# Four key buffers, shared normalising, one counting product a group, and edge groups of two chunks in rings of fourteen and eight

**Profile.** The page is one execution under the profiler, slowest core; times in us unless marked ns, Lnnn a source line. Parts: engine busy times, 40 slices in busy tenths (PEclk is TensorE's granted clock), DMA queues, the critical chain, the costliest instruction groups (busy, mean ns, idle before and its releaser), DMA issues.

```text
span 2061.8 us, 35409 instructions
## 1 busy us (share of the span) xinstructions
PE 1287.9 (62%) x6700; PEld 835.2 (41%) x6701; DVE 891.8 (43%) x3290; ACT 514.7 (25%) x1337; POOL 947.1 (46%) x987
## 2 busy tenths in 40 slices
PE   2555774344344354666767686777777778778886
PEld 1333442111112122344535354454544555456675
DVE  4432331222222333445444455454655555557443
ACT  3621210011111111213222233232323333334222
POOL 5835556656665545345444444444453334421100
PEclk9998996565565666778777787798988877989998
DMA  7262227322322223233333333333333333332342
GB/s 213 92 199 65 77 75 248 97 77 86 91 86 75 85 74 110 82 118 107 121 93 114 117 115 92 111 110 122 112 123 105 107 104 97 120 98 89 110 121 70
DMA packets 134347, 222.11 MB, mean 108 GB/s; under 512 B 29076, under 2 KB 79339, under 8 KB 134234
## 3 DMA queue, kind: packets, MB, share of 16 engines
q0 software_dynamic: 42800, 115.65, 18.8%
q1 hardware_dynamic: 72852, 96.19, 14.8%
q10 hardware_dynamic: 18582, 9.23, 1.7%
HBM read 187.88 MB, written 34.81 MB: 108 GB/s over the span
## 4 chain that ended last, share of the span: by engine, by line
issue 29%; PE 24%; DVE 19%; another core or an unknown queue 13%; DVEq 6%; POOL 4%; ACT 2%; ACTq 1%; DMA 1%; SPq 0%; POOLq 0%
PE pA L857 7%; DVE shared L1307 4%; PE pY L947 3%; POOL shared L465 3%; PE pH L958 3%; PE pH L836 3%; DVEq L1263 2%; PE pX L925 1%; DVEq L1251 1%; DVE onehot L1255 1%; ACTq L660 1%; PE pQ L829 1%; PE pX L921 1%; PE pT L829 1%
## 5 line engine op out<-in xcount | busy, mean ns | idle before, releaser
L547 POOL DMA_INDIRECT shared<-table,idx x784 | 767.5, 979 | 543.4 <-issue 265.9
L857 PE MATMUL pA<-shared,onehot 128*128 x976 | 382.2, 485 | 390.8 <-issue 257.0
L857 PEld LDWEIGHTS pA<-shared,onehot 128*128 x976 | 112.1, 115 | 628.7 <-issue 587.8
L1255 DVE TENSOR_TENSOR onehot<-tile_iota,dst_t 128x512 f32 x244 | 160.7, 693 | 195.8 <-remote 76.7
L947 PE MATMUL pY<-w2s,shared 128*128 x832 | 210.5, 402 | 55.4 <-issue 37.4
L500 POOL DMA_INDIRECT rows<-rows_sb,row_at x49 | 49.8, 1017 | 384.6 <-issue 384.6
L958 PE MATMUL pH<-shared 128*128 128x128 f32 x1664 | 208.8, 285 | 9.3 <-issue 9.2
L958 PEld LDWEIGHTS pH<-shared 128*128 128x128 f32 x1664 | 198.1, 198 | 28.1 <-issue 28.1
L947 PEld LDWEIGHTS pY<-w2s,shared 128*128 128x128 f32 x832 | 160.7, 200 | 90.9 <-issue 70.5
L860 PE MATMUL pD<-c,onehot 128*128 128x1 f16 x976 | 183.2, 188 | 0.0
L667 ACT ACTIVATE shared<-pA,rdeg 128x256 f32<-128x256 f32 x49 | 23.2, 473 | 619.9 <-DVE rdeg L1320 313.6
(11 more groups left out here) (260 smaller groups left out, 1853.0 us busy)
## 6 DMA issues: line engine op xcount, KB each, us to landing
shared<-in_L_ffn_w_dram SPq DMA_DIRECT2D x104, 512.0 KB
shared<-table,idx POOLq DMA_INDIRECT x784
w2s<-in_L_ffn_w_dram ACTq DMA_DIRECT2D x8, 1024.0 KB
rows<-rows_sb SPq DMA_DIRECT2D x7, 1040.0 KB
shared<-rows SPq DMA_DIRECT2D x52, 130.0 KB
shared<-in_x_dram SPq DMA_DIRECT2D x12, 512.0 KB, 10.1
table<-w2s SPq DMA_DIRECT2D x12, 512.0 KB, 2.9
shared<-in_x_dram SPq DMA_DIRECT2D x48, 128.0 KB
```

Of the source, the lines that this page charges most:

```text
L547: g.indirect_dma_start(gathered[:, s * G + j, :], None, table[:, :], bass.IndirectOffsetOnAxis(ap=idx[:, q * G + j:q * G + j + 1], axis=0) ...
L857: m = pe.matmul(pA[:, :], onehot[:, n % OQ, j, :], gathered[:, (f % RQ) * G + j, :], start=False, stop=stop)
L1255: v.tensor_tensor(onehot[:, n % OQ, :, :], tile_iota[:, :].rearrange("p (a n) -> p a n", a=1).broadcast_to([P, G, P]), dst_t[:, bass.ds(ch ...
```

**Starting point.**

| | us |
|---|---|
| median of 3 runs (2070.01 to 2077.22) | 2070.26 |
| the profiled execution's own time | 2064.07 |
| its span | 2061.8 |
| TensorE busy, matmul | 1287.9 (62%) |
| VectorE busy | 891.8 (43%) |
| ScalarE busy | 514.7 (25%) |
| GpSimd busy | 947.1 (46%) |
| DMA | 222.11 MB, mean 108 GB/s |

**Computes.**

```python
xn = layernorm(x)
h = segment_sum((xn @ W + b)[src], dst, 6250) / maximum(deg, 1)[:, None]
q, k = elu(xn @ wq + bq) + 1, elu(xn @ wk + bk) + 1            # 8 heads of 32
kv, k_sum = einsum('lhd,lhe->hde', k, xn @ wv + bv), k.sum(0)
mix = ((q @ kv) / (q @ k_sum + 1e-6)) @ wo + bo
x = x + h + mix
z = layernorm(x)
e, p = argmax(softmax(z @ gate_w + gate_b)), max(softmax(z @ gate_w + gate_b))
x = x + p * (relu(z @ w1[e] + b1[e]) @ w2[e] + b2[e])          # rows past the capacity: 0
```

**Modification.** Sizes first: a group becomes two chunks, the ring of gathered groups goes from 7 to 14 places (28 chunks both times) and the ring of one-hot matrices from 4 to 8 (16 chunks both times). The key pass has four buffers in SBUF and four banks in PSUM in place of two, and projects three tiles ahead; the sums of the first tile's groups in it are asked for twice on two tiles of three. Two of the four tiles of a batch are normalised by VectorE in place of GpSimd. Five of the small weight loads move from ACT's queue to the end of the table stores on SP's, and the turning of edges and of weights is spread between the turns of tiles. In the steps the degrees are counted by one product a group, with the all-ones matrix as the stationary side and the group's one-hot matrices (128 x 256) moving, and VectorE takes the diagonal of it; VectorE moves on to the next tile's one-hot matrices, and adds the scaled sum, before it works on the tile before's output; and an expert's second bias is loaded to all partitions and added by VectorE, where TensorE added it by a product.

```diff
-G = 4
-RQ = 7
-FIRST = 4
+G = 2
+RQ = 14
+FIRST = 8
...
-PACK = 256
+PACK = 512
...
-OQ = 4
-EARLY = 4
+OQ = 8
+EARLY = 8
...
-LAG = RQ - 2
+LAG = RQ - 4
+KB = 4
+HALF_B = NB // 2
+TICKS = [t for t in range(RING_X, NT) if t % 3]
...
# keys: buffers and banks
-            return (pT, pQ)[t % 2][:, 0:GW]
+            return (pT, pQ, pX, pY)[t % KB][:, 0:GW]
...
# gpsimd: normalising, and the gather's look at finished rows
-                for j, t in enumerate(batch_tiles(i)):
-                    g.tensor_scalar(xall[:, t, 0:D], xall[:, t, 0:D], mv[:, t, 0:1], rstd[:, i % 2, j:j + 1],
+                for t in batch_tiles(i)[0:HALF_B]:
+                    g.tensor_scalar(xall[:, t, 0:D], xall[:, t, 0:D], mv[:, t, 0:1], rstd[:, t:t + 1],
                                     ALU.subtract, ALU.mult).then_inc(S["ln_xn"], 1)
...
-                if q % 2 == 0 and not (first and q < RQ):
+                if q % 4 == 0 and not (first and q < RQ):
                     events(tile, tend, done_r, f)
...
# tensor: keys
-                if t >= 2:
-                    pe.wait_ge(S["kb_ok"], t - 1)
+                if t >= KB:
+                    pe.wait_ge(S["kb_ok"], t - KB + 1)
...
-                project(0)
+                for t in range(KB - 1):
+                    project(t)
                 for t in range(NT):
-                    if t + 1 < NT:
-                        project(t + 1)
+                    if t + KB - 1 < NT:
+                        project(t + KB - 1)
...
-                    if t >= RING_X and t % 2 == 1:
+                    if t in TICKS:
+                        sum_some()
                         sum_some()
# tensor: sums of a group
...
                         if j == G - 1 and not final:
                             m.then_inc(S["slots"], 1)
-                        m = pe.matmul(pD[:, 0:1], onehot[:, n % OQ, j, :], ones16[:, 0:1], start=False, stop=stop)
+                    m = pe.matmul(pD[:, 0:G * P], ones16, onehot[:, n % OQ, :, :].rearrange("p g n -> p (g n)"), start=False, stop=False)
                     m.then_inc(S["oh_slots"], 1)
+                    if final:
+                        pe.matmul(pD[:, 0:1], zero16, any16[:, 0:1], start=False, stop=True).then_inc(S["agg_done"], 1)
...
 def sum_some():
...
-                    with pe.Fori(pe.snap(now_r), pe.snap(next_r)) as f:
-                        add(f, False)
-                    pe.reg_mov(now_r, next_r)
+                    now, last = pe.snap(now_r), pe.snap(last_r)
+                    with pe.If(now < last):
+                        add(now, False)
+                        pe.reg_add(now_r, now_r, 1)
+                        pe.sem_inc(S["pe_hold"], 1)
...
# tensor: an expert's second layer
-                        pe.matmul(pY[:, 0:D], hs[:, c, :], w2s[:, bass.ds(e * FC * D + c * D, D)], start=(c == 0), stop=False)
-                    pe.wait_ge(S["b2_in"], j * 16 + 16)
-                    pe.sem_inc(S["pe_hold"], 1)
-                    pe.matmul(pY[:, 0:D], tri[0:1, :], b2r[0:1, :], start=False, stop=True).then_inc(S["y_ps"], 1)
+                        ins = pe.matmul(pY[:, 0:D], hs[:, c, :], w2s[:, bass.ds(e * FC * D + c * D, D)], start=(c == 0), stop=(c == FC - 1))
+                    ins.then_inc(S["y_ps"], 1)
...
# vector: normalising
+                for t in batch_tiles(i)[HALF_B:]:
+                    v.tensor_scalar(xall[:, t, 0:D], xall[:, t, 0:D], mv[:, t, 0:1], rstd[:, t:t + 1],
+                                    ALU.subtract, ALU.mult).then_inc(S["ln_xv"], 1)
...
# vector: degrees
+                    counts = pD[:, 0:G * P].rearrange("p (g n) -> p g n", g=G)
+                    k(v.tensor_tensor_reduce(out=counts, in0=counts, in1=ident[:, :].rearrange("p (a n) -> p a n", a=1).broadcast_to([P, G, P]),
+                                             scale=1.0, scalar=0.0, op0=ALU.mult, op1=ALU.add, accum_out=cnt[:, 0:1]))
...
# vector: an expert's rows
-                    v.tensor_scalar(y1, pY[:, 0:D], jrow[:, j % JB, C_PRB:C_PRB + 1], None, ALU.mult).then_inc(S["y_sb"], 1)
+                    v.wait_ge(S["b2_in"], j * 16 + 16)
+                    v.sem_inc(S["dve_hold"], 1)
+                    v.tensor_tensor(y1, pY[:, 0:D], b2r, ALU.add).then_inc(S["y_sb"], 1)
...
+                    k(v.tensor_scalar(y1, y1, jrow[:, j % JB, C_PRB:C_PRB + 1], None, ALU.mult))
...
# vector: order of a step
                         late()
                         degrees(t)
+                    if inner or t + 1 < NT:
+                        next_tile(t)
+                    if inner or t < NT:
+                        combine(t)
                     if inner or 1 <= t <= NT:
                         node_out(t - 1)
...
                     if inner or t < NT:
-                        combine(t)
                         shares(t)
                     if inner or t + 1 < NT:
                         queries(t + 1)
-                        next_tile(t)
```

More of the change, by code:

```diff
@@ L113, in gps_block @@
         bvs = upper_of(D)
+        thr = upper_of(64)[:, 0:NT]
         xts = sb("xts", [P, NT, DK, P])
@@ L277, in keys_ps, with normed @@
         def keys_ps(t):
-            return (pT, pQ)[t % 2][:, 0:GW]
+            return (pT, pQ, pX, pY)[t % KB][:, 0:GW]
+        def normed(eng, t):
+            i, j = t // NB, t % NB
+            if j < HALF_B:
+                eng.wait_ge(S["ln_xn"], i * HALF_B + j + 1)
+            else:
+                eng.wait_ge(S["ln_xv"], i * HALF_B + j - HALF_B + 1)
         def load_plan(eng, j, k):
@@ L324, in _ @@
                 sp.dma_start(tab_v[t0:t0 + n, :, :].rearrange("t p d -> p t d"), tall[:, t0:t0 + n, :]).then_inc(S["tab_st"], 16)
+            with nc.allow_non_contiguous_dma(reason="bias columns"):
+                sp.dma_start(b1s[:, :], b1.rearrange("e (c p) -> p (e c)", p=P)).then_inc(S["w_more"], 16)
+                sp.dma_start(bqs[:, :], bq.rearrange("(k p) -> p k", p=P)).then_inc(S["w_more"], 16)
+            sp.dma_start(wqs[:, :, :], wq.rearrange("(k p) n -> p k n", p=P)).then_inc(S["w_more"], 16)
+            sp.dma_start(bvs[0:1, :], bv.rearrange("(a n) -> a n", a=1)).then_inc(S["w_more"], 16)
+            sp.dma_start(gbs[:, :], gate_b.partition_broadcast(P)).then_inc(S["w_more"], 16)
             sp.wait_ge(S["rows_z"], 2)
@@ L629, in _ @@
                     low(t - 2)
-                if t == 2 * NB:
+                if t == 3 * NB:
                     for w, b in enumerate((pH0, pH1)):
@@ L639, in features @@
                 a.activation(kb[:, b, :], kb[:, b, :], ACT.Exp).then_inc(S["ke_ok"], 1)
-            a.wait_ge(S["kv_used"], 2)
+            a.wait_ge(S["kv_used"], KB)
             for t in range(NT):
-                if t >= 2:
+                if t >= KB:
                     a.wait_ge(S["kv_used"], t + 1)
-                features(t, t % 2)
-            a.wait_ge(S["kv_used"], NT + 2)
+                features(t, t % KB)
+            a.wait_ge(S["kv_used"], NT + KB)
             for k in range(DK):
@@ L761, in _, with turn_edges @@
             pe.wait_ge(S["ident_ok"], 2)
-            for a, (b0, b1_) in enumerate(((pT, pQ), (pX, pY))):
+            def turn_edges(a):
                 pe.wait_ge(S["e_f32"], a + 1)
                 for b in range(EBLK):
-                    o = (b0, b1_)[b // 4][:, (b % 4) * P:(b % 4 + 1) * P]
+                    o = ((pT, pQ), (pX, pY))[a][b // 4][:, (b % 4) * P:(b % 4 + 1) * P]
                     ins = pe.transpose(o, edge_f(a)[:, b, :], ident[:, :])
@@ L770, in turn @@
             def turn(t):
-                pe.wait_ge(S["ln_xn"], t + 1)
+                normed(pe, t)
                 if t >= 2:
@@ L777, in turn @@
                 ins.then_inc(S["xt_ps"], 1)
[L779 to L784, removed]
+            turn_edges(0)
             for t in range(NT):
                 turn(t)
-                if t == 4 * NB:
+                if t == NB:
+                    turn_edges(1)
+                if t == 2 * NB:
+                    pe.wait_ge(S["w_in"], 16 * 7)
+                    for w, b in ((wgs, pH0), (wos, pH1)):
+                        for k in range(DK):
+                            for i in range(DK):
+                                ins = pe.transpose(b[:, i * D + k * P:i * D + (k + 1) * P], w[:, k, i * P:(i + 1) * P], ident[:, :])
+                        ins.then_inc(S["gw_wide"], 1)
+                if t == 5 * NB:
                     pe.wait_ge(S["gw_sb"], 2)
@@ L837, in sum_keys @@
                 ins.then_inc(S["kv_used"], 1)
-            pe.sem_inc(S["kv_used"], 2)
+            pe.sem_inc(S["kv_used"], KB)
             pe.sem_inc(S["slots"], FIRST)
             pe.sem_inc(S["oh_slots"], OQ)
-            with pe.register("held") as at_r, pe.register("pair") as pair_r, pe.register("now") as now_r, pe.register("last") as last_r, pe.register("next") as next_r:
+            with pe.register("held") as at_r, pe.register("pair") as pair_r, pe.register("now") as now_r, pe.register("last") as last_r:
```

(71 more changed lines are left out.)

57 lines of the change are left out of this document (25 added, 32 removed).

**After the run.** Faster: a run takes 4.1% less time than it did.

The changed kernel takes 1985.57 us (1981.13 to 1988.44, 8 runs) where the kernel before took 2070.14 us on the same chip (2062.2 to 2077.22, 8 runs): a ratio of 0.9593 with a 95% interval of 0.9573 to 0.9613. The profiled execution has a span of 1992.4 us. Of all runs in this document one counts as slow, that of 1966.57 us of the changed kernel with groups of four, and without it that kernel's median is 1935.71 us, 0.948 of the kernel before.

What follows compares the result with a forecast made beforehand. TensorE's queue was taken to bound the key pass and steps, GpSimd's gathers about 320 to 800 us. 15 + 40 + 60 + 40 + 30 + 24 - 10 - 73 = 126 us saved from 2070.26, about 1944; predicted 1940, range 1835 to 2020.

Steps and rivals of the forecast that it cites:

- VectorE's order: Steps from 800 to 1950 us: one-hot matrices built right after the degrees should save 60 of TensorE's 73.9 us of waits.
- The start: Normalising and key pass, before the steps: 15 us saved by halving GpSimd's normalising, 40 us in the key pass.
- the shared normalising: GpSimd's 65.2 us of normalising: half goes to VectorE, ScalarE still passes over each tile three times; 15 us saved.
- the key pass: TensorE idles 64.6 us before the summing products; four buffers hide most, doubled calls for groups refill part: 40 us saved.
- the gathers set the pace: From about 320 to 800 us GpSimd's gathers, unchanged in number, set the order, not TensorE's queue.
- a gap of 0.69 us: TensorE's sum loop in the steps: each turn costs this gap; about 106 added turns lose 73 us.
- a shorter last group: Steps: a tile's last group, coded after the loop, is half as long, worth 40 us of TensorE's queue time.
- fewer products at tile borders: Sums in the steps: 880 chunk products where there were 976; 96 at 0.25 us each save 24 us.
- The wide count: Degrees in the steps: one wide product a group replaces nearly free counting products beside each chunk; some 10 us lost.
- The bias: Experts' second bias in the steps: its products on TensorE take 30.7 us, of which 30 go.
- The way to the other side: All 196 added groups cost some 270 us, waits merely move, about 190 us return: near 2150 us; slower had chance 0.11.

**Why the prediction was right, and where its sum was off.**

The forecast was faster by about 126 us, 1940 us in a range of 1835 to 2020; measured were 1985.57 us, 85 us less than the 2070.14 of before. The direction and the main part, VectorE's order, hold; the gain is two thirds of the forecast, and part of the way to it was another than the forecast had. A point below is a hundredth of the time of the kernel before.

**The main cause is VectorE's order of a step.** The kernel before built the next tile's one-hot matrices after it had worked on the tile before's output, which itself waits for a product that TensorE runs after the sums: so TensorE's sums, VectorE's output and VectorE's one-hot matrices stood in one chain, tile after tile. The change builds the one-hot matrices and adds the scaled sum as soon as the degrees are there, while TensorE is still at the projection. The new order alone, in the kernel before, gave a ratio of 0.9682 (0.963 to 0.9734), all of it in the steps after the eleventh tile, 65.6 us; the forecast had 60 us for it. Taken out of the changed kernel, it costs 8.3 points (1.0422 against 0.9593), so that without it the change would have been a loss. TensorE's waits for one-hot matrices over the whole span went from 128.1 to 2.0 us.

That 65.6 us meet the forecast 60 is partly luck. With the new order alone TensorE's waits for one-hot matrices in these steps fell from 73.0 to 10.4 us, as forecast, but its idle time ahead of the experts' first layer rose from 9.3 to 55.2 us, and all its idle time fell by only some 20 us (304.9 to 284.9). The other 45 us are shorter busy time for the same products (770.2 to 724.7 us), at a granted clock of 0.86 in place of 0.82 of full speed. The forecast had no term for the clock.

**The start is the term that was furthest off.** 55 us were forecast, 15 for the shared normalising and 40 for the key pass, and the first tile ended 16.6 us earlier. The key sums do start 21.6 us earlier (102.6 against 124.2 us), but not by the sharing: with normalising by GpSimd alone and two key buffers, and the rest of the change in place, they still start at 105.3 us. Which of the other moves at the start did it (weight loads, the turning of edges and weights) was not tried. The 40 us of the key pass did not come: the key sums last 195.7 us where they lasted 186.6, and TensorE's wait for VectorE's features ahead of them stayed at 43.7 us (43.3 before). The four buffers are worth something all the same: with two of them the key sums last 233.0 us, the first tile ends 35 us later, and the whole loses 2.4 points (0.9836, 0.9765 to 0.9907). Groups of two alone, in the kernel before, lengthen the key sums to 203.4 us and delay the first tile by 20.5 us; with groups of four in the changed kernel it ends only 6.1 us earlier, on a chip that is 1.4% faster. So the buffers mostly hide what the small groups cost there.

**The groups of two were mis-sized where the gathers set the pace.** The forecast charged a gap of 0.69 us for 106 added turns of the sum loop in the steps after the tenth tile, 73 us, gave 64 us back for a shorter last group (40) and fewer products at tile borders (24), and held that before 800 us the gathers set the pace, so that added turns there would be free. Groups of two alone, in the kernel before, cost 139 us (a ratio of 1.0666, 1.0612 to 1.072), that is 0.71 us net for each of the 195 added groups. In the profiled executions 79.0 us of the loss fall ahead of the eleventh tile and 64.3 us behind it, so added turns are not free under the gathers. Either nothing of the 64 us was given back, or a turn costs more than its gap of 0.69 us; that two turns of two chunks take 2.60 to 2.70 us there, and one of four 1.80, speaks for the second.

In the changed kernel the price is smaller: with groups of four put back it took 0.9506 of the time of before (0.9415 to 0.9597) against 0.9593 (0.9573 to 0.9613) with groups of two, about a point, and the runs cannot say for sure that it isn't zero. The forecast's own net for them, 73 less 64, was 9 us, so this is not where most of its 41 us went. So most of what groups of two lose in the old order the new order hides. How, in detail, was not tried.

The length of a turn does not follow that of its products: 1.41 to 1.45 us for two chunks and the wide count, whether a pair of products takes 0.63 us at a granted clock of 1.00 or 1.03 us at 0.50. That the addresses, waits and branch of TensorE's sequencer fill the rest is likely, but no run takes them apart. The Trainium skill, "Advanced Engine Details and Errata", section "Clock Domains", says that TensorE's sequencer is not behind the gate of its array's clock; the trace agrees, with turns 1.41 and 1.45 us apart while a pair of products takes 0.63 and 1.03 us. The Trainium skill gives about 108 ns for a compare-and-branch, in the section "Control Flow Timing" of the same page; the traces have no row for it, and a turn of 1.43 us must hold much more than one.

The wide count was put at 10 us. A turn of two chunks takes 1.41 to 1.45 us with it and 1.30 to 1.35 us with a count for each chunk; 0.1 us in each of some 250 turns of the steps would be 25 us, an estimate from these turns. No run has the wide count by itself.

**The bias.** 30 us were forecast. Putting the product back costs 3.2 points (0.9913, 0.9867 to 0.9958), some 66 us; the profiled executions show 27.7 us in the steps and 11.0 us in the jobs after the last tile, which the forecast counted only up to 1950 us, and 14.4 us less between the first and the eleventh tile, where there are no jobs.

**What was lost between the first and the eleventh tile** (16.1 us longer than before) is due to the small groups, not to the order: with groups of four the stretch took 436.1 us, with the old order 494.2 us, in the changed kernel 477.5 us, and groups of two alone lengthen it by 58.5 us. Two kernels with other parts undone took 463.1 and 468.1 us, so differences of some 10 us mean little here. It was expected that the old order would shorten it, since rows are placed sooner then; it did not.

**What the parts do not say.** They do not add up. Put one on the other, the order alone gives 0.9682, the rest of the change with groups of four 0.9506, groups of two 0.9593: start, bias and wide count together gave some 36 us that way, where the forecast had 55 + 30 - 10 = 75. Undone one at a time in the changed kernel, start and bias are worth 2.4 and 3.2 points, some 116 us. Each part hides or uncovers what others cost, so the 41 us that are missing cannot be split among the terms for certain; by the stages of the profiled executions, the start has the largest share (16.6 us of 55).

**The way to the other side** that the forecast named (added groups at 0.69 us and as much again, the waits only moved, 2150 us) is, in its time, what happens without the new order: the changed kernel with the old order took 1.0422 of the time of before. With the new order some of the waits did move, but less than went: in the changed kernel TensorE's idle time in the steps after the eleventh tile is 240.6 us, where it was 304.9.

**What to carry to other kernels.**

Where two engines take turns in a loop, look for work of the one that needs nothing of the other's current result, and put it ahead of the work that does: here a few lines of order decided whether the whole change was a gain. Before a loop is cut into smaller pieces, read the distance of its turns at a high and at a low clock; if they are equal, the length of the products does not set it, and added turns cost time, under transfers too. Where a wait goes, add up all idle and busy time of the engine in that stretch: part of the wait may come up elsewhere, and part of the gain may be the clock. Undo each part of a bundled change by itself, and also put it alone into the kernel before: here one part alone made that kernel 6.7% slower, and with the rest of the change around it hardly cost a point.

**What the runs showed of the hardware.**

The distance of the turns did not follow TensorE's clock, as told above. The granted clock in turn changed with VectorE's order alone: over the whole execution it was 0.823 to 0.827 in four runs with the new order and 0.802 to 0.812 in seven runs of the kernel before on the same chip. Not expected either, and not explained: in one stretch where gathers follow each other, VectorE's instructions come microseconds apart though no wait is shown. VectorE in the changed kernel, one loop of one-hot matrices (the wait on the ring is left out in this loop):

```profile
511.20 0.42 DVE L1292 TENSOR_TENSOR onehot<-tile_iota,dst_t 128x256 f32 x1 [0.18 <-issue]
511.81 0.43 DVE L1292 TENSOR_TENSOR onehot<-tile_iota,dst_t 128x256 f32 x1 [0.19 <-issue]
516.75 0.42 DVE L1292 TENSOR_TENSOR onehot<-tile_iota,dst_t 128x256 f32 x1 [4.52 <-issue]
521.71 0.42 DVE L1292 TENSOR_TENSOR onehot<-tile_iota,dst_t 128x256 f32 x1 [4.53 <-issue]
527.36 0.43 DVE L1292 TENSOR_TENSOR onehot<-tile_iota,dst_t 128x256 f32 x1 [5.23 <-issue]
```

The same loop runs with idle times of 0.18 us and, a few turns on, of 4.5 to 5.2 us; from 505 to 535 us GpSimd issued 18 gathers, and the DMA queue of instructions moved one packet. TensorE then waited 16.5 us for the scaled sum that comes after this loop. In the step shown above, at 1335 us, with two gathers issued meanwhile, the same loop has idle times of 0.18 to 0.20 us throughout. No run was made to find out what holds the engine there.
